# Token-wise gating, moved weight splits and one-hots, and paired high and low parts in the first mixture of a two-layer network

### Which function is being tuned?

```python
x = x + L0_conv(ln_c(x), ...)                  # x: (8, 128, 16, 16) f32; linear attention over 256 pixels an image
t = to_tokens(x); t = t + L0_ffn(ln_t(t), ...) # 2048 tokens of 128 channels, mixture of 8 experts
x = from_tokens(t, x)
x = x + L1_conv(ln_c(x), ...)                  # 1x1 squeeze, then 1x1 and 3x3, concatenated
t = to_tokens(x); t = t + L1_ffn(ln_t(t), ...) # mixture of 16 experts
x = from_tokens(t, x)

def ln_t(v, eps=1e-05):                        # ln_c is the same over channels, with eps 1e-06
    return (v - mean(v, -1)) / sqrt(var(v, -1) + eps)

def L0_ffn(x, gate_w, w1, b1, w2, b2):         # top 2 of 8, hidden 512
    topk_vals, topk_idx = top_k(x @ gate_w.T, 2); topk_w = softmax(topk_vals)
    for e in range(8):
        out += comb[:, e:e+1] * (gelu(x @ w1[e].T + b1[e]) @ w2[e].T + b2[e])

def L1_ffn(x, w_gating, w1, w2):               # top 2 of 16, capacity 64 slots for each image and expert
    raw_gates = softmax(x @ w_gating)
    # first and second choice, running counts give the slots, tokens beyond the capacity are dropped
    expert_inputs = einsum('bnd,bnec->ebcd', x, dispatch)
    hidden = relu(einsum('ebcd,edh->ebch', expert_inputs, w1))
    output = einsum('ebcd,bnec->bnd', einsum('ebch,ehd->ebcd', hidden, w2), combine)
```

### What was edited?

Both gatings compute tokens as rows at once: eight matmuls a half take a tile of 128 tokens of X as the stationary operand and the centring matrix, with the centred gate columns beside it, as the moving one. ScalarE squares the centred tokens, VectorE sums them (`moments`) and scales logits and tokens by the reciprocal deviation (`token_values`); the separate centring, variance, spreading, logit and transpose matmuls of those two norms are gone. The first mixture's eight weight splits all move into the attention stage, and of the eleven early ones of the second mixture each third chunk from 20 takes one, instead of each second from 13. Squares of weights, the sums over them, copies of dispatched tokens and one-hots move too. In the first mixture VectorE makes high parts of two chunks (and of one) and low parts of two chunks with one instruction, and the down product runs 4 chunks behind instead of 3.

```diff
...
-    LAG = 3
+    LAG = (4, 3)
...
+        def TOK(g):
+            return psum[:, 4 * g * BANK:(4 * g + 4) * BANK].rearrange("p (t n) -> p t n", t=TL)
...
-        GATING0 = skewed(["centre", "variance", "spread", "logits", "firsts"], LAG0)
-        BETWEEN = ["back", "back again", "centre", "variance", "spread", "squeeze", "expand", "centre again", "variance again",
-                   "spread again", "logits", "firsts", "seconds"] + IMAGES
+        GATING0 = skewed(["tokens", "moments", "masks", "firsts"], LAG0)
+        AFTER = [f"after image{b}" for b in range(IMG)]
+        FIRST_AFTER = [f"after first image{b}" for b in range(IMG)]
+        BETWEEN = ["back", "back again", "centre", "variance", "spread", "squeeze", "expand",
+                   "tokens", "moments", "logits", "masks", "firsts", "seconds"]
+        for b in range(IMG):
+            BETWEEN += [IMAGES[b], AFTER[b]]
...
-            for t in range(TICKS):
+            for t in range(CHUNKS + LAG[mixture] + 1):
                 order += [(f"chunk{mixture}", t)] + others.get(t, [])
             return order
 
         first_others = {3 + 4 * b: [(FIRST_IMAGES[b], 1)] for b in range(IMG)}
-        first_others |= {5: [("gates", 0)], 18: [("gates", 1)], 1: [("hots", 1)]}
-        BACK0 = (49, 54, 55, 56, 57, 59, 60, 61, 62, 63, 64, 65, 66, 67, 67, 67, 67)
+        for b in range(IMG):
+            first_others[5 + 4 * b] = [(FIRST_AFTER[b], 1)]
+        first_others |= {2: [("gates", 0)], 19: [("gates", 1)], 1: [("hots", 1)]}
+        BACK0 = (49, 54, 55, 56, 57, 59, 60, 61, 62, 63, 64, 65, 66) + (68,) * 8
         for t, name in zip(BACK0, BETWEEN):
             first_others[t] = first_others.get(t, []) + [(name, 0)]
-        ORDER0 = [("hots", 0)] + [(name, 0) for name in FIRST_IMAGES] + with_ticks(0, first_others)
-        BACK1 = (8, 11, 12, 13, 15, 16, 17, 19, 20, 21, 22, 23, 25, 27, 28, 29, 30)
+        ORDER0 = []
+        for b in range(IMG):
+            ORDER0 += [(FIRST_IMAGES[b], 0), (FIRST_AFTER[b], 0)]
+        ORDER0 += [("sums", 1)] + with_ticks(0, first_others)
+        BACK1 = (8, 11, 12, 13, 15, 16, 17, 19, 20, 21, 22, 23, 24, 25, 26, 27, 28, 29, 30, 31, 31)
         second_others = {1: [("gates", 0)], 9: [("sums", 2)], 35: [("gates", 1)], 54: [("back", 0)]}
         for t, name in zip(BACK1, BETWEEN):
...
-        FIRST_SPLITS = 2
-        SPLITS = {("centre", 0): 1, ("variance", 0): 1, ("variance", 1): 1, ("logits", 0): 2, ("logits", 1): 1}
-        SQUARES = {("attention", 0): 6, ("centre", 0): 2, ("spread", 0): 2, ("firsts", 0): 6, ("firsts", 1): 6}
-        SPLITS0 = {("chunk0", 13 + 2 * n): 1 for n in range(EARLY)}
-        SQUARES0 = {}
+        FIRST_SPLITS = E0
+        SPLITS = {}
+        SQUARES = {("attention", 0): 4, ("masks", 0): 6, ("masks", 1): 6}
+        SPLITS0 = {("chunk0", 20 + 3 * n): 1 for n in range(EARLY)}
+        SQUARES0 = {("first image0", 0): 3, ("first image1", 0): 3}
         SPLITS1 = {("chunk1", 10 + n): 1 for n in range(E1 - EARLY)}
         SQUARES1 = {("chunk1", n): 2 for n in range(E1 - EARLY)}
...
+            def tokens(L, i, g):
+                pe.wait_ge(x_done[g], (2 * i + 1) * NH)
+                for h in range(NH):
+                    for j in range(h * TL // NH, (h + 1) * TL // NH):
+                        last = mm(TOK(g)[:, j, 0:P + L.E], tile(X, g, j), centre_gate[:, i, 0:P + L.E],
+                                  start=True, stop=True)
+                    last.then_inc(cen_done[g], 1)
...
+            for name, at, n in (("gate", 8, E0), ("wgate1", 16, E1)):
+                mm(V(1)[:, BANK + at:BANK + at + n], c("cen"), s(name), start=True, stop=True)
             mm(V(1)[:, BANK:BANK + 1], c("cen"), s("bq"), start=True, stop=True).then_inc(bq_psum, 1)
-            pe.wait_ge(bq_centred, 1)
+            pe.wait_ge(bq_centred, 3)
...
             for g in range(G):
+                if g == 1:
+                    weight_sums(0)
...
+                if g == 1:
+                    pe.wait_ge(scale_ready, 1)
...
-            pe.wait_ge(kroot, G)
-            weight_sums(0)
-            for g in range(G):
-                if g == 1:
-                    pe.wait_ge(scale_ready, 1)
+            for g in range(G):
...
-            def logits(L, i, g, wg):
-                pe.wait_ge(xn_ready[g], NH * (2 * i + 2))
-                for j in range(TL):
-                    last = mm(V(g)[:, j * L.E:(j + 1) * L.E], tile(XN, g, j), wg, start=True, stop=True)
-                last.then_inc(logit_done[g], 1)
-                for j in range(TL):
-                    last = nc.tensor.transpose(U(g)[:, j * P:(j + 1) * P], tile(XN, g, j), c("ident"))
-                last.then_inc(xnT_done[g], 1)
...
-                if LAG <= t < CHUNKS + LAG:
-                    u, st = (t - LAG) // ns, (t - LAG) % ns
-                    pe.wait_ge(lo_ready[i], t - LAG + 1)
+                if LAG[i] <= t < CHUNKS + LAG[i]:
+                    u, st = (t - LAG[i]) // ns, (t - LAG[i]) % ns
+                    pe.wait_ge(lo_ready[i], t - LAG[i] + 1)
...
+            def token_squares(i, g):
+                n = 2 * i + 1
+                for h in range(NH):
+                    act.wait_ge(cen_done[g], n * NH + h + 1)
+                    op(half(SQ, g, h).rearrange("p (t c) -> p t c", c=P),
+                       TOK(g)[:, h * TL // NH:(h + 1) * TL // NH, 0:P], ACT.Square).then_inc(sq_ready[g], 1)
...
             def std(n, g, eps):
                 act.wait_ge(var_done[g], n + 1)
-                op(STD[:, g, :], V(g)[:, 0:TL], ACT.Sqrt, bias=eps_of[eps]).then_inc(std_ready[g], 1)
+                if n % 2 == 0:
+                    op(STD[:, g, :], V(g)[:, 0:TL], ACT.Sqrt, bias=eps_of[eps]).then_inc(std_ready[g], 1)
+                else:
+                    op(STD[:, g, :], RSTD[:, g, :], ACT.Sqrt, bias=eps_of[eps], scale=1.0 / P
+                       ).then_inc(std_ready[g], 1)
...
                 act.wait_ge(kvsum_done, g + 1)
                 op(kn[:, g, 0, :], V(g)[:, BANK:BANK + IMG], ACT.Sqrt).then_inc(kroot, 1)
-            squares(SQUARES[("attention", 0)])
+                high_weights(2 + 2 * g)
             for g in range(G):
                 act.wait_ge(attn_done, g + 1)
                 op(SQ[:, g, :], V(g), ACT.Identity, bias=s("bv")).then_inc(attn_ready, 1)
-            high_weights(FIRST_SPLITS)
+            high_weights(2)
+            squares(SQUARES[("attention", 0)])
 
             def high_tokens(i, g):
...
             def high_tokens(i, g):
                 act.wait_ge(xnT_done[g], i + 1)
-                op(XT[:, g, 0], U(g).rearrange("p (t c) -> p t c", t=TL), ACT.Copy, scale=XS
+                op(XT[:, g, 0], XN[:, g].rearrange("p (t c) -> p t c", t=TL), ACT.Copy, scale=XS
                    ).then_inc(xth_ready[g], 1)
...
+                dve.wait_ge(kroot, g + 1)
+                link(v_.tensor_scalar(kn[:, g, 1, :], kn[:, g, 0, :], 1e-12, float(NPX) ** 0.5, ALU.max, ALU.mult))
+                link(v_.reciprocal(kn[:, g, 2, :], kn[:, g, 1, :]))
+                v_.tensor_tensor(KVN[:, g], V(g)[:, 0:IMG * P].rearrange("p (b d) -> p b d", b=IMG),
+                                 kn[:, g, 2, :].unsqueeze(2).broadcast_to([P, IMG, P]), ALU.mult).then_inc(kscaled, 1)
+                if g == 0:
+                    scales(0)
+                low_weights(1)
...
                 dve.wait_ge(qbc_done, g + 1)
                 v_.tensor_tensor(Q2[:, g, :], Q2[:, g, :], U(g), ALU.mult).then_inc(qn_ready, 1)
-            scales(0)
+                low_weights(1 + g)
             for g in range(G):
                 dve.wait_ge(proj_done, g + 1)
                 for h in range(NH):
                     v_.scalar_tensor_tensor(out=half(X, g, h), in0=U(g)[:, h * BANK:(h + 1) * BANK], scalar=s("bln"),
                                             in1=half(X, g, h), op0=ALU.add, op1=ALU.add).then_inc(x_done[g], 1)
-            low_weights(FIRST_SPLITS)
+            low_weights(FIRST_SPLITS - 5)
 
...
             def low_tokens(i, g):
                 dve.wait_ge(xth_ready[g], i + 1)
-                v_.scalar_tensor_tensor(out=XT[:, g, 1], in0=U(g).rearrange("p (t c) -> p t c", t=TL), scalar=XS,
+                v_.scalar_tensor_tensor(out=XT[:, g, 1], in0=XN[:, g].rearrange("p (t c) -> p t c", t=TL), scalar=XS,
                                         in1=XT[:, g, 0], op0=ALU.mult, op1=ALU.subtract).then_inc(xtl_ready[g], 1)
+
+            def moments(i, g):
+                dve.wait_ge(sq_ready[g], (2 * i + 2) * NH)
+                v_.tensor_reduce(RSTD[:, g, :], SQ[:, g].rearrange("p (t c) -> p t c", t=TL), AX_X, ALU.add
+                                 ).then_inc(var_done[g], 1)
+
+            def token_values(L, i, g):
+                dve.wait_ge(std_ready[g], 2 * i + 2)
+                link(v_.reciprocal(RSTD[:, g, :], STD[:, g, :]))
+                link(v_.tensor_tensor(r(g, 6, L.E), TOK(g)[:, :, P:P + L.E], wide(RSTD[:, g, :], L.E), ALU.mult))
```

(117 more changed lines are left out.)

39 lines of the change are left out of this document (14 added, 25 removed).

### What does the profiler show before the change?

How to read it: one execution, slowest core, us unless ns; L and a number is a source line. 1 busy time by engine, 2 the same in 40 slices (tenths; PEclk the granted TensorE clock), 3 DMA queues, 4 the chain that set the end, 5 groups by cost and what they waited for, 6 DMA issues and landing times.

```text
span 469.1 us, 8014 instructions
## 1 busy us (share of the span) xinstructions
PE 368.8 (79%) x3185; PEld 282.1 (60%) x3185; DVE 282.4 (60%) x536; ACT 241.8 (52%) x401; POOL 81.3 (17%) x76
## 2 busy tenths in 40 slices
PE   4998997951774957779989974789997879999333
PEld 2978984851232634546767572377767748999333
DVE  1246135565659669999896547468836866666200
ACT  2388136757373657886637660676754254443100
POOL 0000000000003000003750000672000000780273
PEclk9796588865797989999989996999999899999855
DMA  8990000000000000013732000121000001431322
GB/s 296 410 397 8 1 1 0 1 0 5 2 1 22 24 22 24 24 47 77 215 92 68 24 22 13 44 74 31 24 24 11 25 22 35 107 89 36 101 60 63
DMA packets 25418, 29.83 MB, mean 64 GB/s; under 512 B 2336, under 2 KB 20896, under 8 KB 25376
## 3 DMA queue, kind: packets, MB, share of 16 engines
q1 hardware_dynamic: 23328, 25.06, 15.5%
q0 software_dynamic: 2048, 4.20, 3.6%
HBM read 19.82 MB, written 9.44 MB: 62 GB/s over the span
## 4 chain that ended last, share of the span: by engine, by line
PE 52%; DVE 20%; issue 11%; ACT 8%; POOL 5%; DMA 3%; POOLq 0%; DVEq 0%; SPq 0%; ACTq 0%
PE psum L545 10%; PE psum L535 10%; PE psum L517 6%; DVE WF L992 5%; PE psum L369 3%; PE psum L376 3%; PE psum L383 3%; POOL XC L1329 2%; PE psum L653 2%; POOL SQ L1329 2%; PE psum L576 2%; DVE HTF L1130 2%; PE psum L439 2%; ACT WF L737 2%; PE psum L491 2%
## 5 line engine op out<-in xcount | busy, mean ns | idle before, releaser
L545 PE MATMUL psum<-WF,HTF 128*128 128x128 f16 x1536 | 109.7, 223 | 10.5 <-DVE HTF L1134 10.5
L545 PEld LDWEIGHTS psum<-WF,HTF 128*128 128x128 f16 x1536 | 97.6, 100 | 33.7 <-DVE HTF L1134 19.4
L535 PE MATMUL psum<-XGF,WF 128*128 128x256 f16 (+1 forms) x576 | 105.8, 312 | 6.4 <-DVE HTF L1141 3.4
L1329 POOL DMA_INDIRECT XC<-y_rows,row x32 | 32.3, 1010 | 225.8 <-DMA y_rows<-YS 217.3
L1141 DVE SCALAR_TENSOR_TENSOR HTF<-psum,HTF 128x512 f16<-128x512 f32 x64 | 44.1, 690 | 38.9 <-ACT HTF L830 38.6
L815 ACT ACTIVATE H<-psum,sm,pre_scale 128x512 f32<-128x512 f32 x64 | 49.4, 774 | 31.3 <-PE psum L535 31.1
L830 ACT ACTIVATE HTF<-psum 128x512 f16<-128x512 f32 x64 | 38.0, 595 | 53.2 <-PE psum L535 53.2
L535 PEld LDWEIGHTS psum<-XGF,WF 128*128 128x128 f16 x576 | 51.4, 99 | 20.1 <-DVE HTF L1141 4.6
L1134 DVE SCALAR_TENSOR_TENSOR HTF<-H,hid_scale,HTF 128x512 f16<-128x512 f32 x64 | 54.5, 852 | 5.1 <-ACT HTF L821 2.6
L784 ACT ACTIVATE XGF<-psum 128x1024 f16<-128x1024 f32 x24 | 24.5, 1021 | 39.9 <-PE psum L517 39.5
L737 ACT ACTIVATE WF<-WF,WS 128x512 f16<-128x512 f32 x48 | 31.9, 713 | 11.4 <-DVE WF L992 10.9
(11 more groups left out here) (162 smaller groups left out, 498.9 us busy)
## 6 DMA issues: line engine op xcount, KB each, us to landing
WF<-in_l1w SPq DMA_DIRECT2D x16, 512.0 KB, 14.7
WF<-in_l0w SPq DMA_DIRECT2D x8, 512.0 KB, 11.2
y_rows<-YS SPq DMA_DIRECT2D x16, 256.0 KB, 2.2
y_rows<-YS SPq DMA_DIRECT2D x32, 128.0 KB, 1.8
X<-in_x SPq DMA_DIRECT2D x2, 512.0 KB, 5.8
out<-X SPq DMA_DIRECT2D x4, 256.0 KB, 2.2
sm<-in_small SPq DMA_DIRECT2D x1, 638.5 KB, 7.8
cst<-in_const SPq DMA_DIRECT2D x1, 576.0 KB, 9.5
```

Source lines behind the costliest of these rows:

```text
L535: last = mm(psum[:, bank * BANK + k * L.SPU:bank * BANK + (k + 1) * L.SPU], weight(L, e, wp, (st * L.CPS + k) * P), XG[:, xp, u * L.SPU:(u ...
L545: last = mm(psum[:, bank * BANK + t * P:bank * BANK + (t + 1) * P], HT[:, v, hp, ch * L.SPU + t * P:ch * L.SPU + (t + 1) * P], weight(L, e ...
L1329: nc.gpsimd.indirect_dma_start(out=buf[:, j, :], out_offset=None, in_=src, in_offset=bass.IndirectOffsetOnAxis(ap=at[:, j:j + 1], axis=0), ...
```

### How fast was the old version?

| | |
|---|---|
| median of 3 runs | 471.75 us (468.39 to 471.94) |
| profiled execution | 470.89 us, span 469.1 us |
| TensorE matmul busy | 368.8 us (79%) |
| VectorE busy | 282.4 us (60%) |
| ScalarE busy | 241.8 us (52%) |
| GpSimd busy | 81.3 us (17%) |
| chain that ended last | PE 52%, DVE 20%, issue 11%, ACT 8%, POOL 5%, DMA 3% |

### What was expected?

It took a chain of short steps to bound the first gating, VectorE the first mixture, and TensorE to be nearly full in the second. Gains of 8, 8, 5 and 6 gave 27 us, or 445; less collisions, 448, between 437 and 461.

### Faster or slower?

The kernel now needs 4.1% less time.

The changed kernel takes 451.91 us (median of 4 runs, 449.68 to 454.91) against 471.85 us before in the same comparison: a ratio of 0.959, with a 95% interval of 0.949 to 0.968. In a later comparison, on another chip, the unedited changed kernel took 452.63 us against 469.14, a ratio of 0.970 (0.960 to 0.980). Ratios in this text compare fast runs alone (a run over 1.5% above the fastest of its kernel counts as slow), so that they can differ from the quotient of two medians.

A forecast was written before the change was run, and what follows sets the result against it.

The forecast's parts named there:

- four terms: Gains forecast for first gating 8 us, first mixture 8, second gating between the mixtures 5, other half's second gating 6.
- First gating: Attention to first dispatch: without variance and spreading matmuls and splits, the chain shrinks from 42 to about 34 us, gain 8.
- the collision that the forecast named: First dispatch: squares in front of ScalarE's copies, the main reason for taking a few us off the summed gain.
- Attention: the eight splits should fit beside it: Attention stage: splits moved there fit beside its matmuls; the slow case had them hold it up by some 10 us.
- First mixture: 131 to 213 us: VectorE, busy 68.5 of 82 us, holds it back; fewer splits and paired parts gain 8 us.
- Gating of the first half between the mixtures: Second gating, centring to end of logits: 12.4 us should need 7 with token matmuls, gain 5 us.
- Gating of the other half inside the second mixture: TensorE, busy 53.8 of 59 us there, loses half of 9.3 us variance and spreading and 2.0 of logits: gain 6.

The follow-up runs named there:

- single parts: Changed kernel, but VectorE makes high and low parts of one chunk at a time and the down product runs 3 chunks behind; 457.56 us, ratio 0.982 to the kernel before.

### Why was the prediction right, and where its steps failed?

The forecast was 448 us with a range of 437 to 461, and 0.92 for faster by over 1%. The measured 451.91 us lies inside, and the direction is clear. Of its four terms, which add up to 27 us, one held, one came with another cause than the one given, and two, 11 us together, brought nothing. That the sum still came near is in part luck: a move that had no term in it made up for some of what was missing.

**The main cause.** The kernel got 16.9 us shorter in the profiled pair, 9.0 of it between the end of the attention and the first activation, and 11.9 between the first activation and the eighth result of the first mixture; the rest adds up to a loss of 4.0, of which 2.2 lie ahead of the gating, where profiles differ by up to 9 us. The second and larger part hangs first of all on the place of VectorE's copies and one-hots of the first dispatch. Put alone into the kernel before, with the gate steps that moved with them, they shortened that stretch from 81.4 to 71.9 us and the time from 469.14 to 461.51 us. Taken out of the changed kernel, with its gate steps left where they are, they lengthened it from 69.3 to 76.0 us and the time from 452.63 to 456.81.

**First gating: 8 us forecast, 8.6 to 10.1 measured; it held.** From the end of the attention to the first activation it took 56.7 us before and 46.6 to 48.1 in seven profiles of kernels that have the new gating. The net hides two larger numbers: up to the first dispatch product it went from 43.8 to 31.8 us, 12.0 less where the forecast had 42 and 34, and from that product to the first activation from 12.8 to 15.8. The forecast named the variance and spreading matmuls, the weight splits between them and, against it, squares in front of ScalarE's copies in the dispatch. The chains of the two stages by line show all three. Before, from 75.5 to 132.2 us:

```profile
by line: PE psum L517 14.2%; issue 10.3%; DVE WF L992 8.5%; PE psum L376 8.4%; ACT WF L737 7.2%; ACT squared L722 7.2%; PE psum L369 6.4%; PE psum L491 6.3%; ACT XGF L784 5.5%; PE psum L383 3.9%; PE psum L494 3.2%; DVE XN L901 2.3%; ACT L81
```

and after, from 77.7 to 125.4 us:

```profile
by line: ACT squared L733 14.6%; issue 14.0%; PE psum L529 10.9%; ACT XGF L798 10.3%; DVE WF L1003 5.8%; DVE XN L1061 5.1%; DVE RSTD L1054 4.9%; ACT WF L748 3.2%; ACT L829 2.7%; DVE XC L1065 2.6%; PE psum L505 2.6%; DVE SQ L1049 2.4%; DVE X
```

The five matmul groups of the old norm (L376, L369, L491, L383, L494) and the product L901 made 30.5% of 56.7 us, 17.3 us; in their place stand the scaling L1061 and the sum L1054 with 10.0% of 47.7 us, 4.8 us, and groups too small for this list. The splits (L992, L737) went from 15.7% (8.9 us) to 9.0% (4.3 us). Squares rose from 4.1 to 7.0 us. With only the squares and sums moved in the kernel before, the part up to the dispatch got 1.3 us shorter (42.6), the dispatch 2.6 longer (15.4), and the stage took 58.0 us. So they are not what shortened it, and the squares between ScalarE's copies, the collision that the forecast named, lengthen the dispatch nearly as much as the whole change did. What the new gating brings and what the moved splits bring was not run apart and stays open; by the chain the larger share is the gating's.

**Attention: the eight splits should fit beside it.** Three of the eight turned out to stand behind the attention's last addition (77.64 to 83.57 us), where they are part of the gating's 4.3 us of splits. The end of the attention came at 77.7 us in the profile of the changed kernel and at 75.5 before. Four profiles with the old attention have it at 70.9 to 75.5 us (mean 73.9), seven with the splits in it at 71.5 to 79.9 (mean 76.1). A cost of some 2 us is possible; no run settles it.

**First mixture: 8 us forecast because VectorE holds it back; 11.9 measured, and the reason was wrong.** The forecast read VectorE's 68.5 busy of 82 us as a limit and took off the five splits that leave the stretch and some fixed costs. The splits were sized right, 7.5 us forecast and 7.1 measured; the paired parts brought 5.3 us, where the sum left room for about half a us. In all, its work there fell by 11.1 us. But with the paired parts, the fourth chunk of lag and the later splits alone in the kernel before, VectorE had 57.8 us to do and the stretch still took 79.4; the whole kernel took 472.4 us against 467.8. What limited it was a loop: TensorE reached the next image's dispatch and waited for a copy that VectorE had queued behind chunks, 11.6 us in two stops. Each stop also lowered the granted clock (0.50 from 148 to 154 us), which takes back part of what a lighter VectorE gives: with the mixture's parts alone TensorE was idle 6.5 us less in the stretch, and its products took 4.5 us more, at a granted clock of 0.89 for 0.94. How much those parts would bring at the old clock was not tried. The forecast saw the moved copies in the diff and gave them no term. The waits of TensorE by cause would have shown them. The terms don't add: copies alone bring 9.5 us, the mixture's parts alone 2.0; in the changed kernel, taking the copies out costs 6.7 us, and the splits at their old chunks 5.3. With the copies moved alone, VectorE is busy 69.0 of 71.9 us, which makes its load the nearest limit then; but with the splits at their old chunks in the changed kernel it is busy only 64.6 of 74.8 us, and 3.2 of the 5.3 us lost are TensorE's products at a lower clock. So that the splits count by VectorE's load alone is not shown. The paired parts and the fourth chunk are worth 4.3 us, seen only up to the back products (99.9 for 104.2 us).

**Gating of the first half between the mixtures: 5 us forecast, 1.8 us lost.** The forecast summed the durations of the new steps and left out the order in which they stand. From the end of the 3x3 convolution's products to the first sum of the softmax it was 14.8 us before (265.49 to 280.26) and is 16.2 after (248.16 to 264.33). The timeline of the changed kernel shows what stands between:

```profile
255.33 0.30 ACT L718 ACTIVATE STD<-RSTD,eps 128x8 f32<-128x8 f32 x1
255.65 1.28 ACT L829 ACT_TABLE_LOAD   x1
256.94 0.78 ACT L829 ACTIVATE H<-psum,sm,pre_scale 128x512 f32<-128x512 f32 x1
257.75 0.72 ACT L835 ACTIVATE HTF<-H,hid_scale 128x512 f16<-128x512 f32 x1
258.60 1.28 DVE L1170 SCALAR_TENSOR_TENSOR HTF<-H,hid_scale,HTF 128x1024 f16<-128x1024 f32 x1 [4.07 <-ACT HTF L835]
259.81 0.19 DVE L1059 RECIPROCAL RSTD<-STD 128x8 f32<-128x8 f32 x1
...
261.62 1.06 ACT L792 ACTIVATE SQ<-XN 128x1024 f16<-128x1024 f32 x1 [3.14 <-DVE XN L1061]
...
262.69 1.28 ACT L872 ACT_TABLE_LOAD   x1
263.98 0.31 ACT L872 ACTIVATE rt<-rt 128x128 f32<-128x128 f32 x1
```

The deviation is ready at 255.63 us, and VectorE takes its reciprocal at 259.81, because the low parts of a chunk come first in its order, behind a table load and an activation. Then the copy of the high parts and a table load stand ahead of the exponential. The page "ScalarE: Activation LUTs" of the Trainium skill, section "What ACT_TABLE_LOAD costs", gives about 1283 ns for the load itself, and the rows here have 1.28 us. With the scaling one chunk earlier and the exponential ahead of the copy, this stretch fell from 16.2 to 13.3 us and the stage from 60.1 to 55.9. That shows the order to have eaten the gain. The new gating is not the only thing that lengthened it: with the mixture's parts alone and the old gating the stretch took 17.0 us, and with the new gating and single parts 16.7, so either of the two moves lengthens it without the other.

**Gating of the other half inside the second mixture: 6 us forecast, 0.7 measured.** The forecast took TensorE's 53.8 busy of 59 us as a sign that each matmul taken out is time. Its work in the second mixture did fall by 5.7 us (132.4 to 126.7), and became idle time: before the position products it waited for VectorE's choices 3.6 us before and 8.9 after.

```profile
349.02 0.47 PE L505 MATMUL psum<-mk,cst 128*128 128x16 f16 x12 [8.85 <-DVE mk L1036]
```

The choices are a chain of small VectorE steps of 0.2 to 0.3 us each, 4.8 us from 344.20 us on, which the change leaves as it was. With 8.5 us of idle matmuls added in that place (and 8.0 in the first half's gating), the stretch from the sums of squares to the dispatch took 19.9 us and not 19.2. The kernel with both took 457.6 us, though, against 451.9 and 452.6 without them on other chips; most of the second mixture's extra 4.6 us stands outside that stretch, and whether the matmuls bring it about stays open.

### What carries over to other kernels?

Look first at what an engine waits for, by cause and by longest wait, and only then at who is busy: taking away two stops of 5 to 7 us brought 9.5 us, where 11 us less work for another engine brought 2.0 with the stops still there. In a kernel with a fixed order on every engine, a step that frees a buffer belongs right behind the step that ends its use, and a shortened chain is worth its sum of durations only if nothing of another chain stands between its steps in the order. Matmuls taken out ahead of a wait for another engine mostly lengthen the wait (3.6 to 8.9 us here), so ask how long the next wait is before counting them.

### What did the runs show of the hardware that was not expected?

**A GpSimd operation stretches a VectorE one.** While GpSimd builds its diagonal matrices (two operations of 128x1024), a VectorE step that meets them takes longer, up to nine times its length. The low part of 128x1024, 1.28 us elsewhere, took 2.73 us in the changed kernel:

```profile
133.29 2.00 POOL L1379 TENSOR_TENSOR XN<-cst,gate 128x1024 f32<-128x1024 f32 x1 [132.84 <-DVE row L1126]
...
133.64 2.73 DVE L1170 SCALAR_TENSOR_TENSOR HTF<-H,hid_scale,HTF 128x1024 f16<-128x1024 f32 x1
...
135.25 2.87 POOL L1379 TENSOR_TENSOR rt<-cst,gate 128x1024 f32<-128x1024 f32 x1
```

The first of the two operations ended at 135.29 us, and the step 1.08 us after it, nearly its usual length.

A step on 10 numbers a partition, 0.18 us where it meets nothing, took 0.41 us in the changed kernel's second mixture and 1.69 us with the matmuls added in the second gatings:

```profile
296.47 1.91 POOL L1384 TENSOR_TENSOR rt<-cst,gate 128x1024 f32<-128x1024 f32 x1
...
296.73 1.69 DVE L933 TENSOR_SCALAR WI<-WP 128x10 uint32<-128x10 uint32 x1
298.46 0.17 DVE L934 TENSOR_SCALAR WI<-WI 128x10 uint32<-128x10 uint32 x1
```

It ended with the GpSimd operation (298.42 and 298.38 us). The three profiles in which this small step was caught so (1.68, 1.69 and 1.64 us: the splits at their old chunks, the added matmuls, the exponential first) are those with the three longest second mixtures, 169.8, 171.3 and 167.8 us. The traces show how. Up to this step the results of the second mixture come at the same times after its start as in the changed kernel, within 0.02 us; from it on, all stands 1.2 to 1.3 us later. TensorE then waits longer, its granted clock falls to 0.50 (306 to 308 us with the added matmuls; 1.00 throughout in the changed kernel), and another 1.3 to 1.5 us are gone. What made the meeting longer stands ahead of it: in these three the first eight products of the first half's dispatch took 1.90 us at full clock and in the changed kernel's two profiles 3.2 to 3.3, at 0.56 to 0.59. So the second mixture began 1.3 us earlier against GpSimd's work, and lost twice that. This is read from the traces; no run was made for it. The page "Trainium Architecture — The Big Picture" of the Trainium skill, section "What this means for kernel authors", says that VectorE and GpSimd share a pair of ports under an exclusive lock, and these rows agree with it.

**A stop of TensorE costs more than its length.** After the 6.66 us stop before a dispatch, four products took 1.89 us, and 1.03 us just ahead of the stop. The granted clock was 0.50 from 148 to 154 us, the lower of its two levels (1.2 GHz). Over the stage, the granted clock was 0.94 before, and 0.98 with the copies moved alone, where the stops for copies are gone.
